# Re-making the written-out order of a four-stage Mamba, SSM and mixture-of-experts kernel: four combines into other mixers, scatters and norms in other places, six more empty expert places

## The chip, the cores and the metric

The kernel runs on one core of one Trainium2 chip. The metric is the device time of one execution in microseconds (us). The engines are TensorE (PE; its weight loads are PEld), VectorE (DVE), ScalarE (ACT), GpSimd (POOL) and SyncE (SP), which here only issues DMAs. Each engine works through its own list of instructions in order.

## The reference

The input has 8 batches of 512 tokens and 256 features, all in float32. Four layers follow one another, each as `x = layernorm(x + layer(x))`:

```python
x = _layernorm(x + _L0_attn_ref(x, ...))   # Mamba: in_proj, 4-tap conv, silu, selective scan, 512 channels x 16 states
x = _layernorm(x + _L0_ffn_ref(x, ...))    # shared expert (704 wide, gated) + 16 experts of 176, top 4
x = _layernorm(x + _L1_attn_ref(x, ...))   # simple SSM, 256 channels x 16 states, constant decay
x = _layernorm(x + _L1_ffn_ref(x, ...))    # 8 experts of 512, top 2
```

## The kernel before, in words

Work is cut into **pieces**, and one list, `ORDER`, says in which order all engines take them. `MIXERS` lists the 16 mixers, one per batch and layer: `("m", b)` is the Mamba of batch b, `("s", b)` the SSM of layer 1. Their order is m0, m1, m2, m3, m4, s0, m5, m6, s1, s2, m7, s3, s4, s5, s6, s7. A Mamba mixer has 32 units `("u", b, k)` of two states each: POOL makes the scan's input (line 789), ACT the decay (875), DVE scans and multiplies (1102, 1106), POOL adds the pair (797), PE sums (1346). An SSM mixer has 16 units `("su", b, k)`: POOL 789, DVE 1099, PE 1354. A unit's buffer is one of four, so POOL makes unit k+1 in piece k and is at most four units ahead of PE's sum.

`back(mixer)` is what follows a mixer: `out` (line 1406, output projection), `ln` (layer norm), `tr` (transposition), `rt` (router), and, after the last batch of a group, `dsp` (where each token's row goes: the slots) and `sc`: for each tile of 128 tokens one scatter per chosen expert (line 831, an indirect DMA that POOL issues). The batches form groups [0], [1, 2], [3, 4], [5, 6], [7]. The pieces of `back` stand between the first units of the mixer that follows.

The **experts** run beside the mixers as pieces `("f", i)`, one place of `SUBS` each, in the stages of `F_STAGES`: `sh` is the shared expert of one batch, `f0` and `f1` the routed blocks of a group. The last number of a stage is how many empty places (`None`) stand before it. Place i does the gate product of sub i+1 on PE, its activation on ACT and DVE, the down product of sub i-2, the store of sub i-4, and, on SP, the load of the rows of sub i+5. A stage of `f0` or `f1` can only be read after its group's last `sc`.

`combine(layer, b)` brings the experts' rows back: `cb` pieces in which POOL issues the gathers of a tile (line 847, 4 per tile in layer 0, 2 in layer 1; four tiles) and, two pieces later, DVE adds them into `r` (line 1247, 16 and 8 operations); then `ln` of `r` (1134, 1137, 1142), and for layer 0 a transposition `ctr`, from which the SSM of that batch starts. `COMBINES` says in which mixer each combine stands.

`merged()` makes `ORDER`. It walks the mixers' pieces and the experts' places with two clocks, `t_pe` and `t_dve`, fed by the costs in `COST` and `SUB_COST` (in us: an expert place of `sh`, `f0`, `f1` 3.27, 3.0 and 3.35 on PE; a `cb` piece 1.59 and an `ln` piece 2.21 on DVE; a combine has six `cb` and three `ln` pieces). It takes an expert place when that one's inputs are in the order already and `t_pe` is 1.7 or more behind `t_dve`; otherwise it takes the next mixer piece. When one side is barred, its clock is moved up to the other's: a combine is barred until its expert stage has ended 4 places before. Each engine then sorts `ORDER` by place plus `LAG`:

```python
def order_of(engine):
    place = {p: n + LAG.get((engine, p[0]), 0) for n, p in enumerate(ORDER)}
    return sorted(ORDER, key=place.get)
```

The sort is stable: of two pieces with the same number, the one earlier in `ORDER` comes first.

Of the kernel before, what the change touches and what calls it, by code (L numbers as in the profile page):

```python
# [13 lines left out]
ACT = mybir.ActivationFunctionType  # L14
# [52 lines left out]
for _name, _n in PARAMS:  # L67
# [8 lines left out]
MIXERS = [("m", 0), ("m", 1), ("m", 2), ("m", 3), ("m", 4), ("s", 0), ("m", 5), ("m", 6), ("s", 1), ("s", 2), ("m", 7), ("s", 3), ("s", 4), ("s", 5), ("s", 6), ("s", 7)]  # L76

F_STAGES = [
# [6 lines left out]
]  # L85

Sub = namedtuple("Sub", "kind stage n q first last")
# [28 lines left out]
def front(mixer):  # L116
    kind, b = mixer
    if kind == "m":
        return ([("in", b, m) for m in range(CB + 1)] + [("xpj", b)]
                + [("dt", b, m) for m in range(CB - 1)] + [("plus", b, 0), ("dt", b, CB - 1), ("plus", b, 1)])  # L120
    return [("xp", b, m) for m in range(KD)] + [("sdl", b)]


def back(mixer):
    kind, b = mixer
    layer = 0 if kind == "m" else 1
    g = GROUP_OF[layer][b]
    first = [("out", b, h) for h in range(2)] if kind == "m" else (
        [("cy", b, m) for m in range(KD)] + [("so", b, h) for h in range(2)])
    ps = first + [("ln", kind, b, i) for i in range(3)] + [("tr", kind, b, k) for k in range(KD)] + [  # L130
        ("rt", layer, b, i) for i in range(3)]
    if b == GROUPS[layer][g][-1]:
        ps += [("dsp", layer, g, i) for i in range(3)]
        ps += [("sc", layer, g, t) for t in range(len(GROUPS[layer][g]) * TT)]
    return ps


def combine(layer, b):
    ps = [("cb", layer, b, t) for t in range(TT + GAT_RING - 1)] + [("ln", f"c{layer}", b, i) for i in range(3)]
    return ps + ([("ctr", b, k) for k in range(KD)] if layer == 0 else [("fin", b)])  # L140

COMBINES = {("m", 4): [(0, 0)], ("m", 5): [(0, 1)], ("m", 6): [(0, 2)], ("m", 7): [(0, 3)], ("s", 3): [(0, 4)], ("s", 4): [(0, 5)], ("s", 5): [(0, 6), (1, 1)], ("s", 6): [(0, 7)], ("s", 2): [(1, 0)], ("s", 7): [(1, 2), (1, 3), (1, 4)]}


def mixer_pieces():
    out = front(MIXERS[0])[:-2] + [("rows", MIXERS[0], 0, w, p) for p in range(4) for w in "bc"]
    for i, mixer in enumerate(MIXERS):
        kind, b = mixer  # L150
        n = (UM if kind == "m" else US) + TAIL
        after = {k: [] for k in range(-1, n)}

        def put(pieces, lo, hi):
            for j, p in enumerate(pieces):
                after[lo + j * (hi - lo) // len(pieces)].append(p)

        if kind == "m":
            for c in range(CB):
                after[4 * c - 3 if c else -1].append(("uu", b, c))  # L160
                after[19 + 4 * c].append(("z", b, c))
            for p in range(4):
                after[13 + p].append(("rows", mixer, 1, "b", p))
                after[14 + p].append(("rows", mixer, 1, "c", p))
        if i == 0:
            after[2] += front(mixer)[-2:]
        if i:
            ps = back(MIXERS[i - 1])
            sent = [p for p in ps if p[0] == "sc"]
            at = 15 if kind == "m" else 2  # L170
            put([p for p in ps if p[0] != "sc"], 0, at)
            put(sent, at, (16 if kind == "m" else 5) if MIXERS[i - 1][0] == "m" else at + 3)
        put([p for layer, cb in COMBINES.get(mixer, ()) for p in combine(layer, cb)], 2 if kind == "m" else 3, 16 if kind == "m" else 13)
        if i + 1 < len(MIXERS):
            nxt = MIXERS[i + 1]
            ps = front(nxt)
            if kind == "s":
                put(ps, 0 if nxt[0] == "m" else 12, 13)
            elif nxt[0] == "s":
                put(ps, 18, 29)  # L180
            else:
                put(ps[:CB + 2], 20, 28)
                put(ps[CB + 2:-2], 28, 33)
                put(ps[-2:], UM, UM + 1)
            for p in range(4):
                for w in "bc":
                    used = (29 + p + (w == "c")) if kind == "m" else 14 + p
                    after[min(used, n - 1)].append(("rows", nxt, 0, w, p))
        after[n - TAIL - 4].append(("hid", kind, b))
        out += after[-1]  # L190
        for k in range(n):
            out.append(("u" if kind == "m" else "su", b, k))
            out += after[k]
    out += back(MIXERS[-1])
    for b in range(BATCH):
        if not any((1, b) in v for v in COMBINES.values()):
            out += combine(1, b)
    return out


COST = {"u": (3.22, 0.91), "su": (2.6, 1.38), "in": (3.56, 2.2), "xpj": (0.2, 3.6), "dt": (0.0, 0.9), "plus": (1.2, 0),
        "z": (1.4, 1.38), "out": (0.8, 5.25), "tr": (0.1, 1.0), "ctr": (0.1, 1.0), "so": (1.4, 1.8), "xp": (0.1, 1.8),
        "sdl": (1.0, 2.0), "cy": (0.8, 1.0), "ln": (2.21, 0), "rt": (2.56, 0.8), "dsp": (2.5, 0.3), "cb": (1.59, 0)}
SUB_COST = {"sh": (1.0, 3.27), "f0": (0.55, 3.0), "f1": (1.01, 3.35), None: (0.0, 0.0)}


def merged():
    mix = mixer_pieces()
    where = {p: i for i, p in enumerate(mix)}
    mixer_no = {m: i for i, m in enumerate(MIXERS)}  # L210
# [53 lines left out]
ORDER = merged()  # L264


LAG = {("DVE", "in"): 1, ("DVE", "cy"): 1, ("DVE", "cb"): 1, ("ACT", "rt"): 3, ("POOL", "uu"): 1, ("PE", "u"): 3, ("PE", "out"): 2, ("SP", "f"): 2, ("SP", "hid"): 2, ("SP", "cb"): 3, ("PE", "cb"): 1, ("DVE", "xp"): 1, ("SP", "u"): 3}


def order_of(engine):  # L270
    place = {p: n + LAG.get((engine, p[0]), 0) for n, p in enumerate(ORDER)}
    return sorted(ORDER, key=place.get)
# [1332 lines left out]
```

## Time and profile before

| What | Before |
|---|---|
| Median of 3 runs | 3310.15 us (3307.82 to 3314.10) |
| Profiled execution: its own time | 3312.49 us |
| Profiled execution: its span | 3310.7 us |
| PE, DVE, POOL, ACT busy | 2551.5, 2292.3, 1639.8, 1125.2 us |
| Mean granted clock of TensorE | 0.865 |

The span runs from the first to the last instruction of the profile; 1.8 us of the execution lie outside it. "Busy" is time in which an engine works on an instruction. No engine is busy throughout, so what counts is in which stretch which engine waits, and for whom.

### The profile page before, as it was taken

To read this page: it belongs to the slowest core of one execution; us is meant where nothing else is said; L and a number is where in the kernel's file an instruction comes from. 1 tells how busy PE (TensorE), PEld (TensorE's weight loads), DVE (VectorE), ACT (ScalarE), POOL (GpSimd) and SP (SyncE) were. 2 spreads that over 40 slices of the span, in tenths; PEclk is the share of its full clock that TensorE was granted. 3 is DMA by queue.
4 is the path that set the end of the run, shared out by engine and by line. 5 is a ranking of instruction groups with operands and counts; after the bars stand their busy time and mean duration, and the time that the engine had idled before them with its cause. 6 is when DMAs were issued, how large, how long until landed. Compare 5 with 4: busy or idle time off the path is not lost.

```text
span 3310.7 us, 32790 instructions
## 1 busy us (share of the span) xinstructions
PE 2551.5 (77%) x8218; PEld 1418.8 (43%) x8218; DVE 2292.3 (69%) x3764; ACT 1125.2 (34%) x2224; POOL 1639.8 (50%) x1063
## 2 busy tenths in 40 slices
PE   3566788654877787788886898687898879788986
PEld 1124345333454634544453445444363434344544
DVE  6987888895898668887985377875537465556333
ACT  3342353432545223444430244441222232222222
POOL 4766455566566376556556146564405444334010
PEclk6667989777988989889998798998899898899898
DMA  4523455224565446756742366665465656468686
GB/s 177 194 84 127 142 184 170 93 64 152 195 192 196 140 150 224 248 170 207 239 144 102 132 205 235 213 220 192 169 215 175 234 197 235 153 226 279 208 292 218
DMA packets 318089, 611.97 MB, mean 185 GB/s; under 512 B 35280, under 2 KB 163408, under 8 KB 317648
## 3 DMA queue, kind: packets, MB, share of 16 engines
q1 hardware_dynamic: 299472, 559.53, 51.2%
q0 software_dynamic: 18432, 50.36, 4.4%
q8 instruction: 70, 1.15, 0.1%
q14 instruction: 115, 0.94, 0.1%
HBM read 509.08 MB, written 100.66 MB: 184 GB/s over the span
## 4 chain that ended last, share of the span: by engine, by line
PE 35%; DVE 19%; issue 12%; POOL 8%; DMA 3%; ACT 2%; SPq 0%; DVEq 0%; POOLq 0%; ACTq 0%
PE gu_ps L1506 10%; DVE da L1102 6%; PE o_ps L1526 5%; PE y_ps L1354 4%; POOL xs_dram L831 4%; PE mix L1335 3%; PE gu_ps L1499 3%; POOL ub L789 2%; DVE r L1247 2%; DVE ub L1106 2%; PE gu_ps L1475 2%; PE y_ps L1346 2%; POOL gat L847 2%; DVE tanh_f L1068 1%; PE o_ps L1519 1%
## 5 line engine op out<-in xcount | busy, mean ns | idle before, releaser
L789 POOL TENSOR_TENSOR ub<-u_buf,b_rows 128x1024 f32<-128x1024 f32 x256 | 605.4, 2367 | 500.7 <-PE y_ps L1346 493.4
L1506 PE MATMUL gu_ps<-gu_w,tx 128*128 128x352 f32 (+1 forms) x1604 | 719.2, 575 | 16.8 <-DMA gu_w<-gu_in 16.7
L1102 DVE TENSOR_TENSOR_SCAN da<-da,ub 128x512 f32<-128x512 f32 x512 | 625.9, 1222 | 104.2 <-POOL ub L789 65.7
L875 ACT ACTIVATE da<-delta,par 128x512 f32<-128x512 f32 x512 | 346.2, 690 | 442.9 <-DVE ub L1106 441.1
L1526 PE MATMUL o_ps<-dn_w,tx 88*128 88x256 f32 (+1 forms) x1604 | 444.2, 402 | 58.5 <-issue 56.7
L1346 PE MATMUL y_ps<-ub,par 128*128 128x512 f32 x512 | 316.8, 707 | 149.8 <-POOL ub L797 105.7
L1526 PEld LDWEIGHTS o_ps<-dn_w,tx 88*128 88x128 f32 (+1 forms) x1604 | 324.1, 204 | 245.8 <-issue 188.6
L904 ACT COPY tx<-gu_ps 128x512 f32<-128x512 f32 (+1 forms) x422 | 217.7, 516 | 598.8 <-PE gu_ps L1483 403.4
L797 POOL TENSOR_TENSOR ub<-ub 128x512 f32<-128x512 f32 x256 | 329.6, 1288 | 126.8 <-DVE ub L1106 126.7
L1068 DVE SCALAR_TENSOR_TENSOR tanh_f<-tanh_f,gu_ps 128x256 f32<-128x256 f32 (+1 forms) x497 | 187.2, 377 | 279.7 <-ACT tanh_f L897 278.6
L1506 PEld LDWEIGHTS gu_ps<-gu_w,tx 128*128 128x128 f32 x1604 | 300.2, 208 | 177.8 <-issue 121.7
L1106 DVE TENSOR_TENSOR ub<-da,c_rows 128x512 f32<-128x512 f32 x512 | 353.7, 691 | 17.6
L1475 PE MATMUL gu_ps<-par,h 128*88 128x128 f32 (+1 forms) x802 | 168.8, 294 | 251.9 <-DVE h L1075 251.5
L1099 DVE TENSOR_TENSOR_SCAN ub<-da,ub 128x512 f32<-128x512 f32 x256 | 296.3, 1203 | 63.2 <-POOL ub L789 51.4
L831 POOL DMA_INDIRECT xs_dram<-xg,slots x192 | 187.3, 976 | 292.3 <-DVE slots L1238 204.8
L847 POOL DMA_INDIRECT gat<-ys_dram,slots x192 | 184.9, 963 | 235.2 <-DMA ys_dram<-yo 154.2
L1354 PE MATMUL y_ps<-ub,par 128*16 128x512 f32 x512 | 258.1, 638 | 38.7 <-DVE ub L1099 38.7
L1475 PEld LDWEIGHTS gu_ps<-par,h 128*88 128x88 f32 (+1 forms) x802 | 93.2, 139 | 449.6 <-issue 432.6
L897 ACT ACTIVATE tanh_f<-gu_ps 128x256 f32<-128x256 f32 (+1 forms) x497 | 177.2, 357 | 284.8 <-PE gu_ps L1499 151.4
L1247 DVE SCALAR_TENSOR_TENSOR r<-gat,wts,r 128x256 f32<-128x256 f32 x192 | 164.2, 856 | 107.8 <-DMA gat<-ys_dram,slots 91.6
L1499 PE MATMUL gu_ps<-xgT,gu_w 128*128 128x256 f32 x768 | 202.3, 413 | 22.1 <-issue 11.1
L1346 PEld LDWEIGHTS y_ps<-ub,par 128*128 128x128 f32 x512 | 102.8, 219 | 260.3 <-POOL ub L797 117.6
(145 smaller groups left out, 2959.2 us busy)
## 6 DMA issues: line engine op xcount, KB each, us to landing
dn_w<-dn_in SPq DMA_DIRECT2D x401, 256.0 KB, 4.2
gu_w<-gu_in SPq DMA_DIRECT2D x198, 512.0 KB, 4.6
gu_w<-gu_in SPq DMA_DIRECT2D x203, 352.0 KB, 3.5
xs<-xs_dram SPq DMA_DIRECT2D x302, 128.0 KB, 3.8
ys_dram<-yo SPq DMA_DIRECT2D x302, 128.0 KB, 4.1
b_rows<-bc_dram SPq DMA_DIRECT2D x64, 512.0 KB, 6.5
c_rows<-bc_dram SPq DMA_DIRECT2D x64, 512.0 KB, 6.6
gu_w<-sgu_in SPq DMA_DIRECT2D x48, 512.0 KB, 4.8
```

The source lines that it names most:

```text
L789: nc.gpsimd.tensor_tensor(ub[:, v % UNIT_RING], src.to_broadcast([P, 2, L]), rows[what][:, slot], ALU.mult).then_inc(bx_done, 1)
L797: nc.gpsimd.tensor_tensor(x[:, 0], x[:, 0], x[:, 1], ALU.add).then_inc(paired, 1)
L831: nc.gpsimd.indirect_dma_start(xs_dram[layer][g % 2], bass.IndirectOffsetOnAxis(ap=slots[layer][:, g, at:at + 1], axis=0), xg[:, MIXER_NO[ ...
L875: nc.scalar.activation(da[j][:], delta[:, c], ACT.Exp, scale=neg_a[:, c, s:s + 1]).then_inc(da_done, 1)
L1102: link(nc.vector.tensor_tensor_scan(da[j][:], da[j][:], x, 0.0, ALU.mult, ALU.add))
L1106: nc.vector.tensor_tensor(x, da[j][:], rows["c"][:, slot, j], ALU.mult).then_inc(bank_free, 1)
L1346: nc.tensor.matmul(y_ps[:], ident, ub[:, v % UNIT_RING, 0], start=(k % 4 == 0), stop=(k % 4 == 3)).then_inc(reduced, 1)
L1354: nc.tensor.matmul(y_ps[0:NST, :], onecol[:, NST - 1 - st:2 * NST - 1 - st], ub[:, v % UNIT_RING, j], start=(k == 0 and j == 0), stop=(k = ...
L1475: last = nc.tensor.transpose(bank[0:n, j * P:(j + 1) * P], h[:, no % H_RING, j * n:(j + 1) * n], ident)
L1499: last = nc.tensor.matmul(bank[:, which * D:(which + 1) * D], w[:, lo:lo + P], xgT[:, k, s.n * D:(s.n + 1) * D], start=(k == 0), stop=(k = ...
L1506: last = nc.tensor.matmul(bank[:, 0:n], tx[:, (first - 2) % TX_RING, 1, k], w[:, k * n:(k + 1) * n], start=(k == 0), stop=(k == KD - 1))
L1526: last = nc.tensor.matmul(o_ps[:, 0:D], tx[0:rows_n, (i - 1) % TX_RING, 0, j], w[0:rows_n, j * D:(j + 1) * D], start=(s.first and j == 0), ...
```

## The change

Nothing is computed differently. Five things in the making of the order are altered: (1) empty places: `f0` of group 0 has 2 before it instead of 5, `sh` 5 has 2 instead of 0, `f1` of group 1 has 9 instead of 5, `f1` of group 2 has 3 instead of 0; (2) four combines stand in other mixers: (0, 1) in s0 instead of m5, (0, 2) in m5 instead of m6, (0, 3) in s2 instead of m7, (1, 0) in s1 instead of s2; (3) the ranges of units over which pieces are spread: an SSM mixer that follows a Mamba gets its scatters all behind unit 2 instead of behind units 2 to 4, a combine in an SSM mixer is spread over units 1 to 12 instead of 3 to 12, and one in a Mamba over 3 to 17 instead of 2 to 15; (4) the planner's PE cost of an `out` piece is 3.15 instead of 5.25; (5) the lags of some pieces on some engines.

```diff
 F_STAGES = [
-    ("sh", 0, None, None, 5), ("f0", 0, None, None, 5), ("sh", 1, None, None, 5),
+    ("sh", 0, None, None, 5), ("f0", 0, None, None, 2), ("sh", 1, None, None, 5),
...
-    ("sh", 5, None, None, 0), ("sh", 6, None, None, 5), ("f0", 3, None, None, 5),
-    ("f1", 1, None, None, 5), ("sh", 7, None, None, 0), ("f0", 4, None, None, 0),
-    ("f1", 2, None, None, 0), ("f1", 3, None, None, 5), ("f1", 4, None, None, 5),
+    ("sh", 5, None, None, 2), ("sh", 6, None, None, 5), ("f0", 3, None, None, 5),
+    ("f1", 1, None, None, 9), ("sh", 7, None, None, 0), ("f0", 4, None, None, 0),
+    ("f1", 2, None, None, 3), ("f1", 3, None, None, 5), ("f1", 4, None, None, 5),
...
-COMBINES = {("m", 4): [(0, 0)], ("m", 5): [(0, 1)], ("m", 6): [(0, 2)], ("m", 7): [(0, 3)], ("s", 3): [(0, 4)], ("s", 4): [(0, 5)], ("s", 5): [(0, 6), (1, 1)], ("s", 6): [(0, 7)], ("s", 2): [(1, 0)], ("s", 7): [(1, 2), (1, 3), (1, 4)]}
+COMBINES = {("m", 4): [(0, 0)], ("s", 0): [(0, 1)], ("m", 5): [(0, 2)], ("s", 2): [(0, 3)], ("s", 3): [(0, 4)], ("s", 4): [(0, 5)], ("s", 5): [(0, 6), (1, 1)], ("s", 6): [(0, 7)], ("s", 1): [(1, 0)], ("s", 7): [(1, 2), (1, 3), (1, 4)]}
...
-            put(sent, at, (16 if kind == "m" else 5) if MIXERS[i - 1][0] == "m" else at + 3)
-        put([p for layer, cb in COMBINES.get(mixer, ()) for p in combine(layer, cb)], 2 if kind == "m" else 3, 16 if kind == "m" else 13)
+            put(sent, at, (16 if kind == "m" else 3) if MIXERS[i - 1][0] == "m" else at + 3)
+        put([p for layer, cb in COMBINES.get(mixer, ()) for p in combine(layer, cb)], 3 if kind == "m" else 1, 18 if kind == "m" else 13)
...
-                put(ps, 18, 29)
+                put(ps, 18, 31)
...
-        "z": (1.4, 1.38), "out": (0.8, 5.25), "tr": (0.1, 1.0), ...
+        "z": (1.4, 1.38), "out": (0.8, 3.15), "tr": (0.1, 1.0), ...
...
-LAG = {("DVE", "in"): 1, ("DVE", "cy"): 1, ("DVE", "cb"): 1, ("ACT", "rt"): 3, ("POOL", "uu"): 1, ("PE", "u"): 3, ("PE", "out"): 2, ("SP", "f"): 2, ("SP", "hid"): 2, ("SP", "cb"): 3, ("PE", "cb"): 1, ("DVE", "xp"): 1, ("SP", "u"): 3}
+LAG = {("DVE", "out"): 2, ("DVE", "rt"): 1, ("DVE", "ln"): 1, ("ACT", "rt"): 3, ("POOL", "sc"): 3, ("PE", "u"): 3, ("PE", "out"): 2, ("SP", "f"): 2, ("SP", "hid"): 2, ("SP", "cb"): 3, ("ACT", "xp"): 1, ("DVE", "xp"): 1, ("SP", "u"): 4}
```

## Rows read from the trace of the kernel before

**Rows 1.** The page: busy times, and PE and DVE in 40 slices.

```profile
PE 2551.5 (77%) x8218; PEld 1418.8 (43%) x8218; DVE 2292.3 (69%) x3764; ACT 1125.2 (34%) x2224; POOL 1639.8 (50%) x1063
...
PE   3566788654877787788886898687898879788986
...
DVE  6987888895898668887985377875537465556333
```

**Rows 2.** Busy time by mixer: stretch, its length, engines (count), PEclk, DMA share.

```profile
887.00:1100.00 213.00, 167.03 (x609) 106.70 (x608) 188.97 (x287) 102.09 (x206) 135.77 (x85) 0.90 0.64 205
1100.00:1239.00 139.00, 113.13 (x364) 64.81 (x363) 86.90 (x154) 28.47 (x49) 72.24 (x49) 0.88 0.34 119
1239.00:1500.00 261.00, 206.61 (x739) 124.34 (x737) 222.20 (x339) 112.88 (x230) 143.91 (x93) 0.90 0.67 218
1500.00:1719.00 219.00, 181.37 (x611) 106.85 (x611) 192.38 (x290) 97.67 (x192) 134.42 (x84) 0.94 0.60 200
1719.00:1845.00 126.00, 91.69 (x297) 51.25 (x296) 65.14 (x127) 16.31 (x33) 68.28 (x49) 0.86 0.29 96
1845.00:1982.00 137.00, 121.86 (x379) 63.34 (x378) 83.26 (x152) 44.79 (x87) 46.31 (x25) 0.86 0.57 181
1982.00:2229.00 247.00, 191.80 (x655) 110.76 (x654) 198.06 (x309) 102.39 (x212) 149.59 (x100) 0.90 0.66 222
```

**Rows 3.** Busy time in three long stretches, columns as before.

```profile
200.00:1100.00 900.00, 634.90 (x2076) 385.64 (x2076) 747.83 (x1104) 363.23 (x669) 544.20 (x337) 0.84 0.46 149
...
2229.00:3311.00 1082.00, 907.86 (x2967) 479.80 (x2965) 535.86 (x1104) 284.25 (x648) 357.64 (x257) 0.89 0.65 216
```

**Rows 4.** POOL in s0, in order of time: start, length, idle before it.

```profile
1106.72 2.35 POOL L789 TENSOR_TENSOR ub<-x2T,b_rows 128x1024 f32<-128x1024 f32 x1
1154.01 1.03 POOL L831 DMA_INDIRECT xs_dram<-xg,slots  x1 [44.94 <-DVE slots L1238]
1155.34 0.97 POOL L831 DMA_INDIRECT xs_dram<-xg,slots  x1 [0.30 <-issue]
...
1170.28 2.36 POOL L789 TENSOR_TENSOR ub<-xp,b_rows 128x1024 f32<-128x1024 f32 x1 [1.32 <-PE y_ps L1354]
...
1188.68 2.36 POOL L789 TENSOR_TENSOR ub<-x2T,b_rows 128x1024 f32<-128x1024 f32 x1
```

**Rows 5.** DVE in s0: the last scans before and after its wait.

```profile
1192.30 2.33 DVE L1099 TENSOR_TENSOR_SCAN ub<-da,ub 128x512 f32<-128x512 f32 x2
1203.81 9.21 DVE L1099 TENSOR_TENSOR_SCAN ub<-da,ub 128x512 f32<-128x512 f32 x8 [9.18 <-POOL ub L789]
```

**Rows 6.** Groups of instructions: count | busy us, mean ns | idle before, and who ended it.

```profile
L1247 DVE SCALAR_TENSOR_TENSOR r<-gat,wts,r 128x256 f32<-128x256 f32 x192 | 164.2, 856 | 107.8 <-DMA gat<-ys_dram,slots 91.6 <-DMA r<-r_dram 11.6
...
L1142 DVE TENSOR_SCALAR r<-r,mv,rstd 128x256 f32<-128x256 f32 x64 | 30.4, 536 | 1.9 <-ACT rstd L965 1.9
...
L1134 DVE BATCH_NORM_STATS2 stat<-r 128x6 f32<-128x256 f32 x64 | 22.3, 410 | 0.1
...
L1137 DVE BATCH_NORM_AGGREGATE mv<-stat 128x2 f32<-128x6 f32 x128 | 12.1, 157 | 1.1
```

**Rows 7.** Line 1247: shortest, median and longest of its operations, in ns.

```profile
L1247 DVE SCALAR_TENSOR_TENSOR r<-gat,wts,r x192: 458/485/7522, 923.5 to 3301.7; 128x256 f32<-128x256 f32 x192
```

**Rows 8.** Line 1247 alone (DVE), in m5, m6, s2 and m7.

```profile
1239.00:1500.00 261.00, 22.74 (x16) 0.90 0.67 218
1500.00:1719.00 219.00, 13.03 (x16) 0.94 0.60 200
...
1845.00:1982.00 137.00, 6.16 (x8) 0.86 0.57 181
1982.00:2229.00 247.00, 14.25 (x16) 0.90 0.66 222
```

**Rows 9.** DVE, then POOL, at 1546 us in m6, in order of time.

```profile
1546.37 4.57 DVE L1247 SCALAR_TENSOR_TENSOR r<-gat,wts,r 128x256 f32<-128x256 f32 x4
...
1546.55 1.26 POOL L797 TENSOR_TENSOR ub<-ub 128x512 f32<-128x512 f32 x1
1547.77 1.25 POOL L808 TENSOR_TENSOR u_buf<-xc,delta 128x512 f32<-128x512 f32 x1
```

**Rows 10.** SP at the end of m4: the last result store of `f0` 1.

```profile
1095.02 0.32 SPq L756 DMA_DIRECT2D ys_dram<-yo  x1
```

**Rows 11.** POOL in s4: the longest wait, and the gathers behind it.

```profile
2484.11 2.35 POOL L789 TENSOR_TENSOR ub<-xp,b_rows 128x1024 f32<-128x1024 f32 x1 [98.62 <-PE y_ps L1354]
2486.61 0.98 POOL L847 DMA_INDIRECT gat<-ys_dram,slots  x1
```

**Rows 12.** PE at 1108 us: the two `out` pieces of one mixer.

```profile
1108.09 3.62 PE L1406 MATMUL mix<-par,y 128*128 128x256 f32 x16
1112.49 3.72 PE L1406 MATMUL mix<-par,y 128*128 128x256 f32 x16 [0.78 <-DVE xg L1291]
```

More of the change, by code:

```diff
@@ L201 @@
 COST = {"u": (3.22, 0.91), "su": (2.6, 1.38), "in": (3.56, 2.2), "xpj": (0.2, 3.6), "dt": (0.0, 0.9), "plus": (1.2, 0),
-        "z": (1.4, 1.38), "out": (0.8, 5.25), "tr": (0.1, 1.0), "ctr": (0.1, 1.0), "so": (1.4, 1.8), "xp": (0.1, 1.8),
+        "z": (1.4, 1.38), "out": (0.8, 3.15), "tr": (0.1, 1.0), "ctr": (0.1, 1.0), "so": (1.4, 1.8), "xp": (0.1, 1.8),
         "sdl": (1.0, 2.0), "cy": (0.8, 1.0), "ln": (2.21, 0), "rt": (2.56, 0.8), "dsp": (2.5, 0.3), "cb": (1.59, 0)}
```

## The prediction, made before the change was run

> **What bounds the kernel now.** I read the page first. PE is busy 77% of the span and DVE 69% [rows 1]: neither fills it. The slices show why: DVE stands at 8 or 9 tenths in the first half, where PE has 5 to 8; towards the end PE stands at 8 or 9 and DVE at 3 to 5. The busy times by stretch say the same in numbers: from 200 to 1100 us DVE works 748 of 900 us and PE 635; from 2229 us on PE works 908 of 1082 and DVE 536 [rows 3]. So there are two regimes: the early kernel is paced by DVE in the Mamba mixers, the late one by what PE still has to do. Between them lies the stretch that this change touches, s0 to m7.
>
> Cut by mixer, that stretch is uneven [rows 2]. m5, m6 and m7 have DVE busy 222 of 261, 192 of 219 and 198 of 247 us (85, 88 and 80%). s0, s1 and s2 have it busy 87 of 139, 65 of 126 and 83 of 137 (63, 52 and 61%), while PE leaves 26, 34 and 15 us idle there. The timeline of POOL shows what holds s0: after unit 3 POOL waits 44.9 us for the slots of group 3 and 4, and then issues 32 scatters [rows 4] at a pitch of 1.27 us (0.97 and 0.30), with a unit's input between each 12; DVE, out of units, waits 9.2 us [rows 5]. DVE's load is thus piled where DVE is full, and absent where it is not.
>
> **The change part by part.** The sum is made against the profiled execution, 3312.5 us (span 3310.7 and 1.8 around it), which lies 2.3 above the median of the runs.
>
> *Lags.* The sort keeps ties, so a piece that is one place later stays in front of its neighbour. On DVE every old lag is 1 and did nothing; the new lags of 1 for `ln` and `rt` do nothing either, unless an `out` with its 2 stands before. `out` gives way to one neighbour. The four or eight `sc` pieces of a Mamba's group stand in a row, so a lag of 3 leaves the first where it is and lets only the last pass two pieces. Each SP and POOL queue is thus nearly as before; the name of the change says more than this part does. Value 0; the cover is that the moved pieces are sub-microsecond ones on DVE, and a whole displaced unit would cost 2.35 us [rows 4].
>
> *Combines out of m6 and m7.* m5 swaps one combine of layer 0 for another. m6 and m7 lose one each. Its additions on DVE take 13.0 and 14.3 us there [rows 8]; its norm 4 x 0.410 + 4 x 0.157 + 4 x 0.536 = 4.4 us [rows 6]. That is 17.4 and 18.7 us off DVE. Bounds: nothing, if PE paces these mixers, and the whole. I weigh each by DVE's busy share, 0.88 and 0.80 [rows 2]: **-15.3 and -15.0, together -30.3**.
>
> *Combines into s0, s1, s2.* In s0 a combine needs 16 gathers at the scatters' pitch. Spread over units 1 to 12, its first two tiles are issued ahead of the scatters, in the 44.9 us wait, at no cost; the 8 gathers of the other two come behind the scatters, where POOL is the one late: 8 x 1.27 = +10.2. In s1 (layer 1, 8 gathers) 4 come behind: +5.1. In s2 the larger combine takes the smaller one's place: DVE's additions go from 8 to 16, 6.2 us more by s2's own row [rows 8], times the share 0.61: +3.8. **Together +19.0.** The bounds are 3.8 (gathers hidden in what DVE and PE still have to do) and 19 plus DVE's part not hidden, below.
>
> *Experts.* The planner books 6 x 1.59 + 3 x 2.21 = 16.2 us of DVE for a combine and matches it with PE work, about five places of 3.0 to 3.35 us by its table. m6 and m7 thus lose some ten places, 31 us of PE; s0 and s1 are offered them. Whether they can take them is the open point: PE idles 60 us there [rows 2], but a routed stage is barred until the scatters are placed, two units earlier than now. Between nothing and all 31 us pushed to the end, I take a fifth, **+6**, since the idle time is twice the need.
>
> *`out`.* One mixer's two pieces take 3.62 + 3.72 = 7.3 us [rows 12]. The planner booked 10.5 and will book 6.3: 4.2 us for each of 8 mixers, 34 us, so about ten places move forward from the tail into Mamba mixers where PE idles 17 to 22% (m6, m7) [rows 2]. Worth between 0 and 34 x 0.17 = 5.7; taken **-5**.
>
> *Earlier gathers in s3 to s7.* Spread from unit 1 instead of 3, the first 8 gathers now pass in front of the long POOL waits (98.6 us in s4, with the gathers right behind it [rows 11]): 10 us of POOL in each of five mixers. The stretch is PE's, which idles 16% [rows 3]: 51 x 0.16 = 8 at most, 0 at least; taken **-4**.
>
> *Empty places.* An empty place has no matmul of its own and costs the planner nothing; six more, and f0 0 with 2. Value 0; bounded by one place's work, 3 us, either way.
>
> Sum: -30.3 + 19.0 + 6 - 5 - 4 = -14.3. 3312.5 - 14.3 = 3298.2; on the scale of the median 2.3 less, **3296 us**.
>
> **A rule against a row.** The additions of line 1247 take 0.485 us in the median and up to 7.5 [rows 7]. In m6 four of them take 4.57 us while POOL multiplies and adds (lines 797, 808) [rows 9]; 16 cost 22.7 us in m5 and 13.0 in m6 [rows 8], against 16 x 0.485 = 7.8 undisturbed. The Trainium skill (SBUF — State Buffer, "SBUF: two separate sides") says that VectorE with two SBUF inputs and a GpSimd operation that reads SBUF exclude each other for a whole instruction. The trace agrees. By that rule an addition that falls beside POOL's unit inputs in s0 would be dear, and one beside a scatter cheap.
>
> **The rivals.**
>
> A. *More comes in than the sum holds.* The added gathers and additions in s0 to s2 vanish under the waits, and all ten places find PE idle: -30.3 + 3.8 - 5.7 - 8 = -40, 3270 us. For it: 60 us of idle PE in s0 and s1. Against it: POOL is busy from 1154 us on in s0 [rows 4].
>
> B. *Slower: the released expert work finds no room.* Place: s0 and s1 up to their scatters. Mechanism: shared-expert places are there, routed ones are barred, so the planner moves its PE clock up instead of placing work, and all 31 us of PE come back at the tail, where PE works 84% of the time. -30.3 + 19 + 31 - 5 - 4 = +10.7; 3321 us. It decides once more than 20 of the 31 us are lost. For it: PE-bound tail [rows 3]; against it: s0's idle 26 us.
>
> C. *No difference.* PE paces m6 and m7 as well (it is busy 83 and 78%), and the -30 is only half real, -15; the rest as forecast: +1, 3311 us.
>
> D. *The lock decides (the skill's rule).* In s0 and s1 the additions land beside POOL's back-to-back unit inputs and cost what they cost in m5, 22.7 instead of 7.8, on a DVE that now waits for POOL: +15 on the forecast, about 3311 us; also no difference.
>
> E. *The moved combine is too early.* The last store of f0 1 is issued at 1095.0 us [rows 10], the gather would stand behind unit 2's input, about 1107. Should the stage end over 12 us later, POOL waits there, but it waits for slots until 1154 anyway; only 45 us of delay would show. Price then the excess, some 10 us: 3306 to 3320. Unlikely.
>
> **How the numbers follow.** A measurement of this kernel tells about 0.2%, 6.6 us, from no change. The forecast (its own range is 3286 to 3304, and 0.2% faster begins at 3303.5) 0.42; A 0.12; B 0.22; C 0.10; D 0.08; E and other regressions of the re-made order 0.06. Faster: 0.42 and A's 0.12, 0.54; slower: B's 0.22 and E's 0.06, 0.28; same: C and D, 0.18. The range reaches to A and B with a few us beyond, 3264 to 3323, which leaves some 2 in 10 out.
>
> **What would show it.** m6 and m7 should be without line 1247 and some 15 us shorter each, or DVE's share there lower; s0 some 10 us longer, with 8 gathers between unit 3's input and the first scatter; the wait for slots in s0 and s1 cut by gathers; line 1247's mean below 856 ns [rows 6] if it falls beside scatters. From 2229 us on the same PE work should start 10 to 20 us earlier and take as long. The prediction is wrong if m6 and m7 keep their length, or if the time from the start of s3 to the end grows by as much as they shrink.

## The result: 2.7% faster, six times what was forecast

The changed kernel takes 3221.16 us in the median of 3 runs (3221.07 to 3225.61), against 3310.15 before: a ratio of 0.9734, 95% interval 0.9712 to 0.9756. That is 89 us less where 14 were forecast, and it lies below the range. A later session with more runs gave 0.9703 (0.9682 to 0.9723), so the gain is about 90 to 100 us. The profiled execution has a span of 3219.3 us.

The page after, the rows that answer to [rows 1]:

```profile
PE 2527.5 (79%) x8218; PEld 1407.8 (44%) x8218; DVE 2278.3 (71%) x3764; ACT 1127.5 (35%) x2226; POOL 1637.9 (51%) x1063
...
PE   4556787665877779789886788769699889998986
...
DVE  5988988895899667998984666965637465557333
```

All engines work as long as before, within 1%. PE's busy time fell by 24 us, at a mean granted clock of 0.873 instead of 0.865, and its idle time by 67; together that is the 91 us of span, and the question is where. One wait of PE lost as much, 67 us over the whole kernel. Before, then after (who waited for whom: us, times, longest):

```profile
PE gu_ps L1475 <- DVE h L1075: 251.5, 117, 11.9
```

```profile
PE gu_ps L1475 <- DVE h L1075: 184.8, 113, 11.3
```

`h` is what DVE makes of an expert's gate product; PE multiplies it on.

The busy times by mixer, m4, s0, m5, m6, s1, s2, m7, and then s3 to the end (columns as in [rows 2]; the last row answers to the last of [rows 3]):

```profile
863.00:1082.00 219.00, 172.69 (x639) 110.93 (x638) 196.10 (x289) 103.19 (x208) 134.34 (x84) 0.91 0.61 202
1082.00:1241.00 159.00, 121.72 (x417) 73.23 (x415) 101.48 (x189) 37.16 (x68) 86.80 (x66) 0.87 0.44 148
1241.00:1490.00 249.00, 207.99 (x731) 123.22 (x730) 216.89 (x342) 113.40 (x233) 144.03 (x92) 0.91 0.71 233
1490.00:1679.00 189.00, 164.58 (x548) 97.29 (x548) 168.89 (x254) 87.62 (x169) 118.75 (x68) 0.94 0.56 189
1679.00:1833.00 154.00, 106.29 (x356) 61.52 (x355) 83.69 (x157) 23.47 (x47) 76.04 (x57) 0.84 0.35 118
1833.00:1966.00 133.00, 119.10 (x388) 59.72 (x387) 81.60 (x155) 48.39 (x95) 54.70 (x34) 0.90 0.63 204
1966.00:2186.00 220.00, 170.87 (x575) 95.63 (x574) 177.43 (x272) 92.74 (x188) 132.87 (x83) 0.91 0.63 208
2186.00:3219.00 1033.00, 903.03 (x2967) 480.37 (x2965) 530.70 (x1104) 284.52 (x650) 358.99 (x257) 0.90 0.67 226
```

Read against [rows 2]: m6 went from 219 to 189 us and m7 from 247 to 220, but s0 from 139 to 159 and s1 from 126 to 154. The stretch in which combines were moved gives 19 us in all. The last row has the largest single piece: from the first unit of s3 to the end the same 2967 matmuls take 1033 us instead of 1082, with PE busy 903 instead of 908 [rows 3], so 44 of the 49 us are idle time of PE. And m0 to m3, which no combine touches, are 26 us shorter.

Cut at POOL's first unit input of each mixer, here and for every run below (us of span; early is m0 to m3, middle m4 to m7, late s3 to the end):

| Kernel | m1 | m2 | m3 | s0 | m5 | m6 | s1 | s2 | m7 | s3 | s4 | s5 | s6 | early | middle | late |
|---|---|---|---|---|---|---|---|---|---|---|---|---|---|---|---|---|
| before | 227 | 217 | 240 | 139 | 261 | 219 | 126 | 137 | 247 | 147 | 190 | 169 | 137 | 841 | 1342 | 1081 |
| changed | 215 | 209 | 234 | 159 | 249 | 189 | 154 | 133 | 221 | 146 | 182 | 149 | 123 | 816 | 1323 | 1033 |

So -26, -19 and -49. (m0, m4 and s7 are left out: 157, 213 and 439 us before, 158, 220 and 432 after.) A second profile of the same changed kernel has 817, 1322 and 1026, so early and middle repeat within 1 or 2 us and late within 7, most of it in s7. The forecast had -5 for m4 to m7 (-30.3 + 19.0 + 6), -4 from s3 on, and nothing but the 5 of `out` for the rest.

What PE waits for from s3 on is `h` again, and that wait lost 38 of the 49 us. Before, then after:

```profile
PE gu_ps L1475 <- DVE h L1075: 84.7, 20, 11.9
```

```profile
PE gu_ps L1475 <- DVE h L1075: 46.3, 15, 11.3
```

Why DVE was late with it shows, for s5, in the rows of line 1247, the additions of a combine. After:

```profile
L1247 DVE SCALAR_TENSOR_TENSOR r<-gat,wts,r 128x256 f32<-128x256 f32 x192 | 148.2, 773 | 54.9 <-DMA gat<-ys_dram,slots 36.6 <-DMA r<-r_dram 13.6
```

In [rows 6] the same row reads 107.8 us idle ahead of the additions, 91.6 of them for gathers that had not landed. This row stood ahead of the prediction, and the prediction used only its mean. 55 us of that wait are gone. Of the 91.6 us, 10 stood in s3, 30 in s5 and 51 from s7 on; after, 5 in s5 and 32 in s7. DVE in s5, kernel before:

```profile
2635.45 2.05 DVE L1247 SCALAR_TENSOR_TENSOR r<-gat,wts,r 128x256 f32<-128x256 f32 x4 [16.21 <-DMA gat<-ys_dram,slots]
2637.41 0.33 DVE L1068 SCALAR_TENSOR_TENSOR tanh_f<-tanh_f,gu_ps 128x176 f32<-128x176 f32 x1
2637.78 0.34 DVE L1075 TENSOR_TENSOR h<-tanh_f,gu_ps 128x176 f32<-128x176 f32 x1
...
2646.84 2.05 DVE L1247 SCALAR_TENSOR_TENSOR r<-gat,wts,r 128x256 f32<-128x256 f32 x4 [3.92 <-DMA gat<-ys_dram,slots]
...
2661.43 2.04 DVE L1247 SCALAR_TENSOR_TENSOR r<-gat,wts,r 128x256 f32<-128x256 f32 x4 [9.68 <-DMA gat<-ys_dram,slots]
```

POOL at that time, kernel before: the end of its wait for slots, a unit's input, and, behind 12 scatters, the first of 16 gathers:

```profile
2611.24 1.03 POOL L831 DMA_INDIRECT xs_dram<-xg,slots  x1 [35.44 <-DVE slots L1238]
...
2618.62 2.37 POOL L789 TENSOR_TENSOR ub<-xp,b_rows 128x1024 f32<-128x1024 f32 x1
...
2628.80 0.98 POOL L847 DMA_INDIRECT gat<-ys_dram,slots  x1 [0.30 <-issue]
```

In the changed kernel POOL issues the first eight gathers of s5 straight after unit 2, before its wait, and DVE's first addition follows at 2566 us with 0.42 us of idle time:

```profile
2519.29 2.35 POOL L789 TENSOR_TENSOR ub<-xp,b_rows 128x1024 f32<-128x1024 f32 x1
2521.80 0.98 POOL L847 DMA_INDIRECT gat<-ys_dram,slots  x1 [0.16 <-issue]
```

```profile
2566.05 2.05 DVE L1247 SCALAR_TENSOR_TENSOR r<-gat,wts,r 128x256 f32<-128x256 f32 x4 [0.42 <-DMA r<-r_dram]
```

Why that is worth time on a stretch that PE paces: DVE takes its list in order, and behind the waiting addition stands an expert's activation (lines 1068 and 1075 above, at 2637 us), for which PE waits. PE around it, kernel before:

```profile
2620.10 1.35 PE L1506 MATMUL gu_ps<-gu_w,tx 128*128 128x352 f32 x4
...
2638.26 0.63 PE L1475 MATMUL gu_ps<-par,h 128*88 128x128 f32 x2 [11.64 <-DVE h L1075]
...
2639.11 2.56 PE L1506 MATMUL gu_ps<-gu_w,tx 128*128 128x352 f32 x4
```

The wait costs a little more than its length: the four matmuls of line 1506 take 2.56 us behind it and 1.35 ahead of it. The granted clock is 1.00 up to 2628 us, and 0.50, the lower of its two levels, from 2638 to 2642 us (stretches as in [rows 2]):

```profile
2618.00:2624.00 6.00, 6.00 (x26) 3.52 (x25) 0.68 (x2) 2.15 (x6) 5.20 (x5) 1.00 1.04 367
2624.00:2628.00 4.00, 2.62 (x8) 0.68 (x6) 0.00 (x0) 0.59 (x2) 3.08 (x4) 1.00 1.03 368
...
2638.00:2640.00 2.00, 1.74 (x6) 1.50 (x7) 2.00 (x3) 0.58 (x1) 1.49 (x2) 0.50 0.45 129
2640.00:2642.00 2.00, 2.00 (x5) 1.16 (x5) 1.89 (x6) 0.00 (x0) 1.60 (x2) 0.50 0.37 98
```

PE's longest wait of s5, before and then after:

```profile
PE gu_ps L1475 <- DVE h L1075: 26.2, 4, 11.9
```

```profile
PE gu_ps L1475 <- DVE h L1075: 5.3, 3, 4.8
```

s5 is 20 us shorter with the same 444 matmuls, PE's idle time there falls from 35 to 16 us, and this wait by 21. Not every late microsecond is of this kind. In s3 10 us of waits for gathers went and s3 is as long as before (147 and 146); in s6 no addition waited for a gather in either kernel, yet PE's wait of 8 us for `h` is gone and s6 is 14 us shorter.

### The profile page after: what moved, and what is told of

Read it like the earlier page. It is cut to its first block, busy times and chain, and to the rows that moved or that the text cites. A ratio compares the mean times of both kernels' runs of the same rounds, so it can differ in the third digit from the quotient of the medians.

```text
span 3219.3 us, 32794 instructions
## 1 busy us (share of the span) xinstructions
PE 2527.5 (79%) x8218; PEld 1407.8 (44%) x8218; DVE 2278.3 (71%) x3764; ACT 1127.5 (35%) x2226; POOL 1637.9 (51%) x1063
## 4 chain that ended last, share of the span: by engine, by line
PE 45%; DVE 28%; issue 13%; POOL 6%; DMA 4%; ACT 3%; SPq 1%; DVEq 0%; ACTq 0%; POOLq 0%
PE gu_ps L1506 11%; DVE da L1102 11%; PE o_ps L1526 6%; PE y_ps L1354 5%; PE mix L1335 4%; PE gu_ps L1499 4%; DVE ub L1106 4%; POOL xs_dram L831 3%; PE gu_ps L1475 2%; PE y_ps L1346 2%; POOL ub L789 2%; DVE r L1247 2%; PE o_ps L1519 2%; PE mix L1460 2%; DVE ub L1099 2%
## 5 line engine op out<-in xcount | busy, mean ns | idle before, releaser
L1506 PE MATMUL gu_ps<-gu_w,tx 128*128 128x352 f32 (+1 forms) x1604 | 706.8, 567 | 14.7 <-DMA gu_w<-gu_in 14.3
L890 ACT COPY yo<-o_ps 128x256 f32<-128x256 f32 x302 | 111.5, 369 | 299.1 <-PE o_ps L1526 281.5
```

The source lines that it names most:

```text
L1506: last = nc.tensor.matmul(bank[:, 0:n], tx[:, (first - 2) % TX_RING, 1, k], w[:, k * n:(k + 1) * n], start=(k == 0), stop=(k == KD - 1))
```

## The experiments

The change was cut into four parts: the lags, the empty places, the planned cost of `out`, and the combines (their mixers and all ranges, among them one that the text of the change does not name: `front` of an SSM mixer is spread from unit 18 to 31 instead of to 29). Each was put alone on the kernel before, and taken alone out of the changed kernel. Each ratio is to the kernel before on the same chip in the same session.

**1. The lags alone** (the `LAG` line of the diff; nothing else).

> The kernel before with the new lags alone. They put each half of an `out` on VectorE behind one unit of the scan in m1 to m4 and m6, and the last scatters behind one or two pieces. The prediction's theory (lags are worth nothing): within 0.2% of before, 3303 to 3317 us. The rival, for which the changed kernel's m1, m2 and m3 speak (12.6, 8.3 and 5.7 us shorter, with no combine in them): VectorE no longer waits for PE's output projection, 5 to 12 us in each of five mixers, 3255 to 3285 us.

Measured 3306.83 us, ratio 0.9986 (0.9972 to 1.0000). m0 to m3 are 7 us shorter, s0 and s1 7 and 10 longer. The total lies where the prediction's theory has it, and the rival's 25 to 55 us did not come; but the parts are not nothing.

**2. The empty places alone** (`F_STAGES` of the diff).

> The kernel before with the new empty places alone. The prediction's theory: an empty place is free, within 0.2% of before. The rival: with f0 0 nearer to the shared expert its blocks start earlier and m1 and m2 gain; and the 4 and 3 further places before f1 1 and f1 2 let SyncE ask for their rows later, so that the late kernel gains: 10 to 40 us less, 3270 to 3300 us.

Measured 3312.42 us, ratio 0.9999 (0.9989 to 1.0009). m1 is 9 us shorter (218) and m7 6, m6, s5 and s6 are 5, 5 and 2 longer: the total does not move.

**3. The planned cost of `out` alone**

```diff
-        "z": (1.4, 1.38), "out": (0.8, 5.25), ...
+        "z": (1.4, 1.38), "out": (0.8, 3.15), ...
```

> The kernel before with the planner's cost of `out` at 3.15 alone. The prediction's theory: some 5 us less, 3305 us. The rival: it sets where expert places stand around the projections of each mixer, and so whether PE's sums wait, 10 to 30 us less; or nothing, since the count of expert subs done at the start of m2 to m4 is the same in both plans (27, 55, 82).

Measured 3313.78 us, ratio 1.0000 (0.9987 to 1.0013). m2 is 9 us shorter, m4 to m7 together 11 longer. The total is not the forecast 5 us less, nor the rival's 10 to 30.

**4. The combines alone** (`COMBINES` and the three ranges).

> The kernel before with the four moved combines and the new ranges alone (scatters behind unit 2, combines from unit 1, front to unit 31). The prediction's theory: -30 in m6 and m7, +19 in s0 to s2, +6 and -4: 3300 us. The rival: the combines cancel in m4 to s2, and the gain is in s4 to s7, where the additions now stand in the waits behind the forced expert stretch: 40 to 60 us less, 3250 to 3270 us, with m1 to m3 unchanged.

Measured 3251.04 us, ratio 0.9810 (0.9789 to 0.9830). Early 842, middle 1331, late 1032: the whole late gain of the changed kernel is here, and none of the early one. The rival's total and place hold. The combines do not cancel in m4 to s2, though: that stretch is 18 us longer, and m7 30 shorter.

**5 to 8. Each part taken out of the changed kernel.** The edits are the reverse of the four above.

> The changed kernel with the old lags. Alone the new lags took about 5 us off the kernel before, 7 of them in m0 to m3, and m0 to s0 gave some back. If the parts of the early kernel add up, this one is 7 to 10 us slower than the changed kernel, about 3230 us; if the lags only pay together with the moved combines, 15 to 25 us slower, 3236 to 3246 us; by the prediction's theory no difference, 3221 us.

> The changed kernel with the old empty places. Alone they shortened m0 to m3 by 9 us and gave it back in s5 to s7. If the give-back was caused by the old place of the combines, this kernel is 8 to 15 us slower than the changed one, 3229 to 3236 us; if the places give back their gain wherever they stand, no difference, 3221 us.

> The changed kernel with the old planned cost of `out`, 5.25. Alone the new cost took 7 us off m0 to m3 and gave 11 back in m4 to m7. If the early gain is kept with the moved combines, 7 to 12 us slower than the changed kernel, 3228 to 3233 us; otherwise no difference, 3221 us.

> The changed kernel with the four combines and all ranges as before, that is the lags, the empty places and the cost of `out` on the kernel before. If the effects of the parts add up, 3221 + 61 = 3282 us, 0.9% below before; if the early gains are always given back as long as the combines stand where they stood, within 0.2% of before, 3303 to 3317 us.

| Without | Median | Ratio to before | early | middle | late |
|---|---|---|---|---|---|
| lags | 3236.12 | 0.9761 (0.9734 to 0.9787) | 824 | 1334 | 1021 |
| places | 3238.33 | 0.9752 (0.9723 to 0.9782) | 828 | 1323 | 1042 |
| cost of `out` | 3232.55 | 0.9740 (0.9707 to 0.9774) | 827 | 1332 | 1029 |
| combines | 3297.16 | 0.9944 (0.9925 to 0.9964) | 820 | 1360 | 1084 |

The intervals of the first three touch that of the changed kernel's first measurement, so no single small part is shown to matter by its total. The early column is firmer: each is 9 to 12 us longer there than the changed kernel. The last row has the three together. By the median they take 0.6% off, between the two expectations; its profile is of the slowest of ten runs (3312.87 us), and there 21 us less early on stand against 18 more in the middle. So the early gain is firm, and what becomes of it in a typical run is not shown.

**9. Only the ranges of the combines.**

```diff
-        put([... combine(layer, cb)], 2 if kind == "m" else 3, 16 if kind == "m" else 13)
+        put([... combine(layer, cb)], 3 if kind == "m" else 1, 18 if kind == "m" else 13)
```

> The kernel before with only the combines' ranges changed: from unit 1 in an SSM mixer (unit 3 before), units 3 to 17 in a Mamba (2 to 15). The combines stay in their mixers. New theory: this holds most of the gain, since in s3, s5 and s7 VectorE's additions waited 64 us in all for gathers that POOL issued behind its own stalls, and 9.5 us in the changed kernel; 35 to 55 us less, 3255 to 3280 us, all of it from s3 on. The prediction's theory: 4 us less.

Measured 3283.91 us, ratio 0.9916 (0.9893 to 0.9938). Late 1035 us, 46 less, as large as in the changed kernel; the middle is 21 us longer (s2 alone 12, where the first combine of layer 1 still stands). The total is 27 us less, short of the 35 to 55 expected, as nothing had been expected in the middle. Its waits ahead of line 1247, in the table of waits:

```profile
DVE r L1247 <- DMA gat<-ys_dram,slots: 32.6, 12, 10.5
```

**10. Only the four moves** (`COMBINES` of the diff).

> The kernel before with only the four combines moved. The prediction's theory: -30 in m6 and m7, +19 in s0 to s2, +6: 5 us less. New theory: m6 and m7 give 25 to 30 us each, s0 and s1 take 20 to 27 each, with the expert subs that go along (6 more done by the start of m5, m6, s2 and m7 in the plan): 0 to 15 us less, 3295 to 3310 us, nothing from s3 on.

Measured 3314.27 us, ratio 1.0006 (0.9989 to 1.0024). m5, m6 and m7 are 14, 26 and 26 us shorter, s0 and s1 40 and 26 longer; the sum is 0.5 us. The moved additions and subs cost s0 more than the 20 to 27 us expected. This is the part on which the prediction spent most of its words, and by itself it is worth nothing.

**11. The gathers four places earlier, all else as before.**

```diff
-LAG = {("DVE", "in"): 1, ...
+LAG = {("POOL", "cb"): -4, ("DVE", "in"): 1, ...
```

> The kernel before with one entry more in the lags: POOL takes the gathers of a combine four places earlier, VectorE's additions stay where they are. If the late gather is what held the late kernel, it gains without any combine moved: 15 to 45 us less, 3265 to 3295 us, with the waits of line 1247 for gathers in s3, s5 and s7 (64 us) down to under 20. If it was only the spreading of VectorE's work that paid, within 0.2% of before.

Measured 3291.30 us, ratio 0.9948 (0.9928 to 0.9968), late 1056 us, 25 less. The waits of line 1247 fell less than expected:

```profile
DVE r L1247 <- DMA gat<-ys_dram,slots: 62.1, 20, 11.0
```

No combine, no range and no DVE instruction was moved here, and the total is some 20 us less. Late gathers did cost time.

**12. The changed kernel with SSM combines from unit 3 again.**

```diff
-        put([... combine(layer, cb)], 3 if kind == "m" else 1, 18 if kind == "m" else 13)
+        put([... combine(layer, cb)], 3 if kind == "m" else 3, 18 if kind == "m" else 13)
```

> The changed kernel with the combines of SSM mixers starting at unit 3 again instead of unit 1. New theory: it gives back what r_range gains, 30 to 50 us, 3250 to 3270 us, from s3 on; waits of line 1247 for gathers reappear in s3, s5 and s7. The prediction's theory: 4 us more than the changed kernel.

Measured 3279.88 us, ratio 0.9913 (0.9887 to 0.9940), 9 us beyond what was expected: this one number carries two thirds of the whole gain. Late +38 us, s0 +13. The wait is back:

```profile
DVE r L1247 <- DMA gat<-ys_dram,slots: 89.4, 20, 13.8
```

**13. The new ranges, but gathers four places late.**

```diff
-LAG = {("DVE", "in"): 1, ...
+LAG = {("POOL", "cb"): 4, ("DVE", "in"): 1, ...
```

> The kernel before with the new ranges of the combines, and POOL taking every gather four places later than the order has it; VectorE's additions stand as in the run with the new ranges alone (3284 us, 27 below before, waits for gathers 32.6 us). If the gain of the ranges comes through gathers that are early enough, it is gone: waits of line 1247 for gathers at 60 us or more, 3295 to 3325 us. If it comes through VectorE's additions and norms standing earlier, 3280 to 3292 us.

Measured 3299.99 us, ratio 0.9961 (0.9942 to 0.9979), against 0.9916 for the ranges with gathers in their place; the two intervals lie just apart (0.9938 and 0.9942), and they are of two sessions. Late 1058 us: 23 of the 46 us are gone.

```profile
DVE r L1247 <- DMA gat<-ys_dram,slots: 78.4, 23, 10.7
```

Set side by side, with the waits of line 1247 for gathers in the whole kernel and PE's waits for `h` from s3 on (us):

| Kernel | waits for gathers | PE's waits for `h`, late | late |
|---|---|---|---|
| before | 91.6 | 84.7 | 1081 |
| changed, from unit 3 (run 12) | 89.4 | 80.9 | 1071 |
| gathers earlier (run 11) | 62.1 | 63.0 | 1056 |
| ranges, gathers late (run 13) | 78.4 | 54.8 | 1058 |
| ranges (run 9) | 32.6 | 39.1 | 1035 |
| changed | 36.6 | 46.3 | 1033 |

The late part follows PE's wait for `h`, but for differences of under 10 us. The waits for gathers are one road to it: earlier gathers alone took 25 us off the late part (run 11), later ones alone put 23 back (run 13). They are not the only one: run 13 has 13 us less of them than the kernel before, and yet PE waits 30 us less and the late part is 23 shorter. What is left there is that all other pieces of a combine, DVE's additions and norms among them, stand earlier. That this is the second road is inferred from what remains; how large each road is was not isolated, as run 11 took away only a third of the waits for gathers.

**14. The changed kernel with gathers earlier still** (the edit of run 11).

> The changed kernel with POOL taking the gathers four places earlier still. On the kernel before that took 20 us off. Here the waits for gathers outside the tail are down to 9.5 us, so little is left to gain: 3210 to 3222 us. By a theory in which gathers on POOL ahead of the units' inputs pay in themselves, 15 us less, 3206 us.

Measured 3232.46 us, ratio 0.9752 (0.9723 to 0.9781): no gain left, and the expectation missed. The wait is 31.4 us instead of 36.6, and s0 and s1 are 6 us longer each. In s0 eight gathers instead of four now stand ahead of the first unit's input behind the wait for slots.

**15. The changed kernel with the scatters spread over units 2 to 4 again.**

```diff
-            put(sent, at, (16 if kind == "m" else 3) if MIXERS[i - 1][0] == "m" else at + 3)
+            put(sent, at, (16 if kind == "m" else 5) if MIXERS[i - 1][0] == "m" else at + 3)
```

> The changed kernel with the scatters of an SSM mixer that follows a Mamba spread over units 2 to 4 again. If the close row of scatters matters in s0 and s1 (32 scatters each, 41 us on POOL), this kernel loses 5 to 15 us there; by the prediction's theory it does not matter, 3221 us within 0.2%.

Measured 3212.35 us, ratio 0.9696 (0.9670 to 0.9722), the fastest kernel so far. s0 is 3 us longer, s1 4 shorter, s3 10 shorter. The loss of 5 to 15 us in s0 and s1 did not come. Whether there is a gain, runs 17 and 18 ask.

**16. The changed kernel without the scatters' lag** (`("POOL", "sc"): 3` taken out).

> The changed kernel without the lag of the scatters on POOL; VectorE's new lags stay. All old lags back cost 4 to 15 us. If VectorE's `out` is what pays, no difference here, 3217 to 3226 us; if the scatters' lag pays (s5 and s7, where scatters stand between units, and m1, m3), 5 to 15 us more, from s5 on or in m1 and m3.

Measured 3231.27 us, ratio 0.9748 (0.9723 to 0.9773). Early 827 us, 11 more than the changed kernel, as without any new lag (824): the early gain of the lags is the scatters', not that of `out` on VectorE. The scans of m3 that waited for POOL, first without that lag, then in the changed kernel:

```profile
771.40 1.23 DVE L1102 TENSOR_TENSOR_SCAN da<-da,ub 128x512 f32<-128x512 f32 x1 [34.32 <-POOL ub L789]
```

```profile
755.56 1.23 DVE L1102 TENSOR_TENSOR_SCAN da<-da,ub 128x512 f32<-128x512 f32 x1 [24.20 <-POOL ub L789]
...
769.17 1.23 DVE L1102 TENSOR_TENSOR_SCAN da<-da,ub 128x512 f32<-128x512 f32 x1 [8.35 <-POOL ub L789]
```

32 scatters in a row starve DVE for 34 us. Let two pieces pass in front of the last ones, and one of them is a unit: two waits of 24 and 8 us, with DVE's and PE's work on a unit between them. The waits add up to nearly the same; m3 is 5 us shorter.

**17 and 18. The changed kernel and run 15's, side by side.**

> The changed kernel, side by side with the one below on one chip: a ratio to before of 0.973, about 3225 us.

> The changed kernel with the scatters spread over units 2 to 4 again, the fastest so far (ratio 0.9696 to before). If the close row of scatters costs, 6 to 14 us under the changed kernel on the same chip; if the two measurements differed by their chip and hour, within 0.2% of it.

Measured 3213.07 us, ratio 0.9703 (0.9682 to 0.9723), and 3208.05 us, ratio 0.9685 (0.9664 to 0.9706). The intervals overlap by most of their width. s3 is 10 us shorter with spread scatters in both of its profiles, but whether the total gains is not settled.

## Why the prediction was wrong, step by step

*What bounds the kernel.* The two regimes were right, but the conclusion was too coarse. "The late kernel is PE's" was taken to mean that waits of DVE and POOL there are cheap. PE idled 174 of 1082 us late [rows 3], and 85 of these 174 were waits for `h` of a DVE that was busy only half the time.

*Earlier gathers in s3 to s7.* This is the step that failed: the term of -4 us. It counted POOL's time, 51 us, and multiplied by PE's idle share: 4 us, 8 at most. Measured: 46 us from s3 on with the ranges alone, 49 in the changed kernel. POOL's time was the wrong quantity. What mattered was who stands behind the gather: DVE's addition, behind it the experts' activations, behind them PE. That wait was in [rows 6], 91.6 us. The range also moved DVE's part of each combine forward, for which the prediction had no term at all, and by run 13 some of the gain comes that way.

*Combines out of m6 and m7, into s0 to s2.* Direction right, sizes off on both sides; that the net is small, as forecast, is luck, since two errors cancel. m6 and m7 gave 30 and 26 us, not 15 each: a combine leaves with the expert subs that the planner had paired with it (4 fewer in m6, 6 in m7, the ten places of the forecast), so the mixer shrinks by both. s0 and s1 took 19 and 28, not 10 and 5, because the subs arrive there too; the planner has 22 subs in s0 instead of 18 and 18 in s1 instead of 13. m5, for which the forecast had no term, is 13 us shorter (14 with the moves alone), and m4 7 longer. Alone the moves are worth nothing (run 10). With the ranges, run 4 has the middle at -11 where the ranges alone have +21 and the moves alone 0: s0 grows by 22 us instead of 40 when its gathers start at unit 1 and not behind the first scatters. The idea that gathers are free in the wait for slots was right in kind; only one tile's four gathers, not two, stand ahead of it in s0, since in the new order six tiles' scatters come between.

*Experts.* "A fifth of 31 us" cannot be read off a run by itself. Rival B, all of it lost, did not happen. Rival C's number fits the moves alone (+0.06%), its reason does not: m6 and m7 gave 26 us each there and not 15 together.

*Lags.* Forecast 0. On DVE the reading of the sort was right, and it gives nothing in total: without the scatters' lag, the early part is as long as without any. But "lets only the last pass two pieces" was called worthless, and it is worth some 10 us in m1 to m3, since one of those pieces is a unit for which DVE waits (run 16). In the kernel before the gain is given back and 5 us are left.

*Empty places and `out`.* Forecast 0 and -5; each takes about 9 and 7 us off m0 to m3 on the kernel before. The reason given for `out`, places moved forward from the tail, is not what happened: the plans have the same number of subs done at the start of m2, m3 and m4, and only two more at the start of s0 and s1. What is left is their order inside a mixer; no run tried that. Together with the lags they make most of the early gain of 26 us (21 in the run without the combines), the second largest error of the sum. Why each of the three leaves the total where it was when it comes alone is not settled: no run isolates it.

*The sum.* Four parts alone give -0.14, -0.01, 0.00 and -1.90%, together -2.05%; the whole gave -2.66%. The forecast added its terms as if they were independent, which for one order of work on five engines they are not.

*Signs of being wrong.* Neither of the two that the prediction named came: m6 and m7 did shrink, and the stretch from s3 on did not grow. Its forecast for that stretch, the same work starting 10 to 20 us earlier and taking as long, did fail: it starts 43 us earlier and takes 49 us less.

*The rule against a row.* Line 1247, still 192 operations of one shape, is busy 148.2 us instead of 164.2. In the trace, 46 of them overlap a two-input operation of POOL before and 34 after, and these take 2.0 and 2.1 us each in the mean; all others take 0.48 to 0.49 us in both kernels. This agrees with the lock between DVE's two-input operations and POOL's that the Trainium skill states (SBUF — State Buffer, "SBUF: two separate sides"). In m5 the swapped combine's 16 additions cost 14.0 us after 22.7 [rows 8], in s6 11.7 after 18.9. Rival D, in which they would cost 22.7 us in s0, did not happen: 12.5 us there. No run tried this lock alone.

## What to carry to other kernels

Before pricing a queue's time, ask what waits behind the instruction that needs its result; a consumer at the head of an in-order queue passes its wait on to everything behind it, and an engine that is "not the bottleneck" can thus be the bottleneck's idle time. Issue a gather ahead of the stall, not behind it: two pieces of lead were nothing once a 35 us wait for slots lay in front of the gather. And read every idle column of a group that the change moves, not only its duration.

## What the runs showed that was not expected

The same kernel gave ratios of 0.9734 and 0.9703 in two sessions, each with an interval of some 0.2%: effects under 0.3% need their partner in the same session. And two edits, one worth nothing measurable and one 27 us by itself (the moves, +0.06%, and the ranges of the combines, -0.84%), gave 60 us in run 4. That run also has the close scatters, which runs 15 to 18 show to gain nothing in the changed kernel, and the wider range of `front`, which no run has by itself; so not all of the 33 us between are shown to be the interplay of the two. In s0, 17 of them are seen.
